# Half of an addition from GpSimd to VectorE, and GpSimd's transfers in twos

## The edit

GpSimd adds the half h = 0 alone; VectorE adds the half h = 1 after its last product of the block, under a semaphore of its own. TensorE waits for the two halves separately, each ahead of the matmuls that read it. GpSimd issues two gathers, two scatters, two gathers, two scatters.

```diff
-        s_vsum = sem("vector_products_added")
+        s_vsum = sem("lower_vector_products_added")
+        s_vsum_hi = sem("upper_vector_products_added")
...
-            def add_products(k, q, h):
-
-                if h == 0:
-                    wait(s_prod, k * STEPS + EV1 + 1)
-                to = prod[:, q, FIRST[EV0] + h, :]
-                pool.tensor_tensor(to, to, prod[:, q, FIRST[EV1] + h, :], ALU.add).then_inc(s_vsum, 1)
+            def add_products(k, q):
+
+                wait(s_prod, k * STEPS + EV1 + 1)
+                to = prod[:, q, FIRST[EV0], :]
+                pool.tensor_tensor(to, to, prod[:, q, FIRST[EV1], :], ALU.add).then_inc(s_vsum, 1)
...
                 if after(k, 1) and (with_gather or k <= NB):
-                    for h in range(2):
-                        add_products(k - 1, 1 - q, h)
+                    add_products(k - 1, 1 - q)
...
-                for t in range(G):
+                for pair in ((0, 1), (2, 3)):
                     if with_gather:
-                        gather(k + 2, q, t)
+                        for t in pair:
+                            gather(k + 2, q, t)
                     if after(k, 2):
-                        scatter(k - 2, q, t)
+                        for t in pair:
+                            scatter(k - 2, q, t)
...
+            def add_products(k, q):
+
+                dve.wait_ge(s_prod, k * STEPS + EV1 + 1)
+                to = prod[:, q, FIRST[EV0] + 1, :]
+                v.tensor_tensor(to, to, prod[:, q, FIRST[EV1] + 1, :], ALU.add).then_inc(s_vsum_hi, 1)
...
                 products(k, q, c, EV1)
                 products(k, q, c, EV2)
+                add_products(k, q)
...
-                pe.wait_ge(s_vsum, (k + 1) * 2)
+                pe.wait_ge(s_vsum, k + 1)
                 to_s(0, w2c[:, 0, :], d[0][:, 0, :], stop=True)
+                pe.wait_ge(s_vsum_hi, k + 1)
                 to_s(1, w2c[:, 1, :], d[0][:, 1, :], stop=True).then_inc(s_contr, 1)
```

## What the kernel has to compute

```python
h = jnp.maximum(_layernorm(x, axis=-1), 0.0)
row, col = src, dst
# fctp_messages(xn = h[col], e), with xn -> xs, xv and e -> es, ev:
s1 = jnp.einsum('ea,eb,abc->ec', xs, es, W1) * (1.0 / np.sqrt(MUL0_N * MUL0_E))
s2 = jnp.einsum('eai,ebi,abc->ec', xv, ev, W2) * (1.0 / (np.sqrt(3.0) * np.sqrt(MUL1_N * MUL1_E)))
out_s = (s1 + s2) * inv_sqrt2
v1 = jnp.einsum('ea,ebi,abc->eci', xs, ev, W3) * (1.0 / np.sqrt(MUL0_N * MUL1_E))
v2 = jnp.einsum('eai,eb,abc->eci', xv, es, W4) * (1.0 / np.sqrt(MUL1_N * MUL0_E))
out_v = (v1 + v2) * inv_sqrt2
tp = jnp.concatenate([out_s, out_v.reshape(out_v.shape[0], -1)], axis=-1)
messages = tp @ Wm + bm
agg = jax.ops.segment_sum(messages, row, num_segments=N_NODES)
upd = jnp.concatenate([h, agg], axis=-1) @ Wu + bu
return x + h + upd
```

## Baseline

| what | before |
|---|---|
| median of three runs | 2,072.17 us |
| profiled execution, its own time | 2,071.15 us |
| span of the profile | 2,069.4 us |
| TensorE (PE) busy | 1,825.2 us, 88% |
| VectorE (DVE) busy | 1,717.0 us, 83% |
| GpSimd (POOL) busy | 1,454.1 us, 70% |
| ScalarE (ACT) busy | 1,275.2 us, 62% |
| granted TensorE clock, mean | 0.958 |
| chain that ended last: PE, DMA, issue, POOL | 33%, 18%, 17%, 15% |

### One profiled run, no edit

One profiled execution on the slowest core, in us unless ns is written; L12 is line 12 of the kernel. 1 busy time (PEld: TensorE's weight loads), 2 busy tenths in 40 slices (PEclk: granted clock), 3 DMA queues, 4 the chain that ended last, 5 costly groups with the idle time before them and its releaser, 6 DMA issues.

```text
span 2069.4 us, 44724 instructions
## 1 busy us (share of the span) xinstructions
PE 1825.2 (88%) x13148; PEld 1081.0 (52%) x13148; DVE 1717.0 (83%) x3276; ACT 1275.2 (62%) x2554; POOL 1454.1 (70%) x1490
## 2 busy tenths in 40 slices
PE   6999999698988988889988989889888899898985
PEld 5888888444444444444444444444444444444443
DVE  7899999398887888888888887888888888888794
ACT  5777777566566666666666566666665566566662
POOL 4455555357777777777777777777777777777775
PEclk9999999799999999999999999999999999999998
DMA  5999999545554555555555555555555555555452
GB/s 174 343 342 314 315 312 301 160 99 107 105 113 100 117 106 108 109 104 111 105 105 107 105 112 102 112 110 108 106 109 109 105 105 107 108 110 105 101 116 34
DMA packets 198776, 290.84 MB, mean 141 GB/s; under 512 B 40834, under 2 KB 123309, under 8 KB 198747
## 3 DMA queue, kind: packets, MB, share of 16 engines
q1 hardware_dynamic: 123256, 226.13, 35.4%
q0 software_dynamic: 75264, 64.28, 22.5%
q10 hardware_dynamic: 226, 0.10, 0.0%
HBM read 107.10 MB, written 106.17 MB: 103 GB/s over the span
## 4 chain that ended last, share of the span: by engine, by line
PE 33%; DMA 18%; issue 17%; POOL 15%; ACT 10%; DVE 3%; SPq 1%; POOLq 1%; ACTq 0%; DVEq 0%
DMA out_rows<-dd_s,row_slot 12%; PE ps L953 11%; POOL out_rows L469 6%; DMA hg<-h_dram,dst_slot 5%; POOL prod L488 5%; POOL hg L459 5%; PE ps L865 3%; PE ps L920 3%; ACT prod L535 3%; PE ps L940 2%; ACT htb L544 2%; PE ps L1004 2%; PE ps L1003 2%; PE ps L867 2%; ACT et_w L548 2%
## 5 line engine op out<-in xcount | busy, mean ns | idle before, releaser
L469 POOL DMA_INDIRECT out_rows<-dd_s,row_slot x392 | 626.5, 1598 | 277.3 <-DMA out_rows<-dd_s,row_slot 164.2
L789 DVE TENSOR_TENSOR prod<-operand,ps 128x1024 f32<-128x1024 f32 x294 | 357.9, 1217 | 246.2 <-PE ps L940 235.7
L784 DVE TENSOR_TENSOR prod<-operand,ps 128x5120 f32<-128x5120 f32 x98 | 537.6, 5485 | 22.9 <-DMA operand<-ht_raw 22.9
L459 POOL DMA_INDIRECT hg<-h_dram,dst_slot x392 | 389.9, 995 | 125.5 <-issue 112.4
L953 PE MATMUL ps<-prod,w1c 128*32 128x512 f32 x1568 | 400.1, 657 | 0.0
L791 DVE TENSOR_TENSOR prod<-operand,ps 128x1024 f32<-128x1024 f32 x294 | 357.3, 1215 | 0.0
L488 POOL TENSOR_TENSOR prod<-prod 128x512 f32<-128x512 f32 x196 | 300.1, 1828 | 21.4 <-DVE prod L791 21.4
L920 PE MATMUL ps<-ident,hg 128*128 128x128 f32 x784 | 122.3, 306 | 177.9 <-DMA hg<-h_dram,dst_slot 177.8
L953 PE MATMUL ps<-prod,w2c 128*32 128x512 f32 x1568 | 268.9, 592 | 0.0
L603 ACT ACTIVATE operand<-ht_raw 32x512 f32<-32x512 f32 x392 | 245.7, 627 | 5.9
L592 ACT ACTIVATE operand<-ps 32x512 f32<-32x512 f32 x392 | 231.8, 591 | 5.9
(11 more groups left out here) (129 smaller groups left out, 3845.7 us busy)
## 6 DMA issues: line engine op xcount, KB each, us to landing
operand<-ht_raw SPq DMA_DIRECT2D x1176, 64.0 KB
h_dram<-prod SPq DMA_DIRECT2D x49, 640.0 KB, 5.3
out_rows<-prod SPq DMA_DIRECT2D x49, 640.0 KB, 3.6
src_rep<-srcf_dram SPq DMA_DIRECT2D x98, 256.0 KB
prod<-in_x SPq DMA_DIRECT2D x27, 640.0 KB, 7.1
prod<-in_x SPq DMA_DIRECT2D x22, 560.0 KB, 5.1
et_dram<-et_w SPq DMA_DIRECT2D x49, 192.0 KB, 5.4
et<-et_dram SPq DMA_DIRECT2D x98, 96.0 KB, 2.0
```

The lines of the kernel that those rows point to most:

```text
L459: pool.indirect_dma_start(out=hg[:, q, t, :], out_offset=None, in_=h_dram, in_offset=bass.IndirectOffsetOnAxis(ap=dst_slot[:, q, t:t + 1], ...
L469: pool.indirect_dma_start(out=out, out_offset=bass.IndirectOffsetOnAxis(ap=row_slot[:, q, t:t + 1], axis=0), in_=dd_s[:, q, t, :], in_offs ...
L784: last = v.tensor_tensor(prod[:, q, f:f + 10, :].rearrange("p (j n) w -> p j n w", j=2), op[:, None, XS:XS + 5, :].to_broadcast(shape), ba ...
L789: v.tensor_tensor(prod[:, q, f:f + 2, :], op[:, XV + i3:XV + i3 + 1, :].to_broadcast([P, 2, W]), banks, ALU.mult)
```

## Timing with the edit

The kernel now needs 9.2% less time.

The kernel takes 1,880.44 us (1,878.72 to 1,881.47), against 2,071.73 us for the kernel before on the same chip: a ratio of 0.9076, 95% interval 0.906 to 0.9092. That is 191.3 us less, or 1.95 us for each of the 98 blocks.

A forecast was written before the change was run, and what follows sets the result against it. GpSimd bounds the kernel; relieved, VectorE and TensorE at 14.6 to 14.9 us come next, with handing over 15.3 us a block for 16.7 us. Over 98 blocks 137 us of 2,072 us go: 1,935 us, range 1,895 to 1,985 us.

The forecast's parts named there:

- GpSimd as the bound before: Edge stage: GpSimd sets the pace with a turn of 16.94 us; TensorE waits for its gathered rows, VectorE for TensorE.
- What the two parts take off GpSimd's turn: GpSimd's turn in the edge stage: one add less and transfers in twos cut about 16.9 us to 14.1 us.
- the covered wait: Third scatter's 2.03 us idle on GpSimd: one more gather before it covers most of this, about 1.3 us a block.
- VectorE's price: VectorE gains an add of 512 columns before the big product: 0.6 us, making 14.6 us a block.
- The handing over: Allowance for VectorE and TensorE passing work to each other: from 14.6 to 14.9 us up to 15.3 us a block.
- TensorE's floor: TensorE's busy time in the edge stage, 14.9 us a block, taken as a next bound close to VectorE's.
- The other side: Slower case: scatters in a row land later and adds collide, block 0.3 us longer, 2,100 us; chance of slower 0.04.

## Review

### Why the prediction was right or wrong

**The main cause of the measured outcome.** Before, GpSimd set the pace of the edge stage with 16.7 us a block; the change brings its own turn down to 14.1 us, and the pace passes to VectorE, which needs 14.72 us with its new addition and runs without a gap (397.47 us busy of 400). 98 x (16.7 - 14.72) = 194 us; measured were 191.3 us (2,071.73 to 1,880.44 us). That VectorE is the new floor was shown by leaving its addition of 0.60 us out: the kernel fell by 54.8 us, 0.56 us a block. With GpSimd's addition left out it took 1,881.32 us, the same. The chain of work that ended last names TensorE and ScalarE (39% and 36%), but the ring that it follows does not hold VectorE's addition, and the block became shorter when that addition was left out.

**GpSimd as the bound before: right.** Either way of relieving GpSimd alone made the kernel faster: transfers in twos alone gave 1,935.57 us, and the split alone gave 1,975.11 us, against 2,072.7 us.

**What the two parts take off GpSimd's turn: right in the sum, in part by luck.** I had taken 1.55 us for the addition and 1.3 us for the covered wait off a turn of 16.9 us, and came to 14.1 us. With VectorE's addition left out, GpSimd's turn is 14.14 us without a wait. The two terms came out otherwise. With the transfers in twos alone a turn is 15.32 us: 1.6 us under the 16.94 us of the turn that I had read, 1.35 us under the mean block of 16.7 us. From 15.32 to 14.14 us, with the same transfers and one addition less, the addition took off 1.2 us, not 1.55 us. Half of 3.10 us was too much, because the record of the two additions (it begins at 1424.11 us) starts 0.55 us before the scatter ahead of them has ended (1424.66 us):

```profile
1423.07 1.59 POOL L469 DMA_INDIRECT out_rows<-dd_s,row_slot  x1 [0.30 <-issue]
```

The third scatter's idle time fell from 2.03 to 0.37 us, because one more gather stands in front of it. That the landing itself got quicker is not shown: 4.92 us passed between the second scatter and the third in the turn read before, and 4.68 us pass after, but after the change the third scatter hardly waits, so that these 4.68 us only bound the landing from above.

**VectorE's price: right.** I had estimated 0.6 us for its addition, from half the columns of a known product; it takes 0.60 us from start to next start. Its busy time was put at 14.0 us a block without it and 14.6 us with it; it is busy for 397.47 us of 400, which is 14.63 us of each 14.72 us. That neither half of the sum comes too late for TensorE was right as well: in 800 us TensorE's matmuls wait only for ScalarE, 21.6 us in all.

**The handing over: wrong, and this is the step that failed.** On top of the fullest engine's 14.6 to 14.9 us I laid 0.4 to 0.7 us for engines that hand over to each other, and came to 15.3 us a block. No row stood behind that term, and it measured 0.1 us: the block is 14.72 us long, VectorE is busy for 14.63 us of it, and its idle time before its vector products fell from 126.5 to 1.4 us in 800 us. The error is 0.58 us x 98 = 57 us, against 55 us between 1,935 and 1,880 us. Counted from VectorE's 14.6 us the handing over is all of it; counted from TensorE's 14.9 us it is 0.4 us, and the rest is that floor. Why so little is lost was not shown: the two buffers of each array may be the reason, but no run took one away.

**TensorE's floor: too high.** I had taken its 14.9 us of busy time a block as a floor near VectorE's. I had seen that part of it ran at a lower clock, and took it whole. The lower clock followed the waits for gathered rows. In the kernel before:

```profile
1206.72 1.09 PE L920 MATMUL ps<-ident,hg 128*128 128x128 f32 x8 [2.71 <-DMA hg<-h_dram,dst_slot]
...
1208.41 1.07 PE L953 MATMUL ps<-prod,w1c 128*32 128x512 f32 x2
...
1212.46 0.60 PE L953 MATMUL ps<-prod,w1c 128*32 128x512 f32 x2
```

After a wait of 2.71 us the granted clock from 1208.40 to 1211.00 us was 0.50 (1.2 GHz), and pairs of matmuls took 1.07 us that take 0.60 us at 2.4 GHz. In the changed kernel the waits are gone, the granted clock in the edge stage is 1.00 where it was 0.96 to 0.97, and TensorE is busy for 389.38 us of 400, which is 14.3 us a block.

**The other side: not seen.** I had named two dangers that would lengthen the block by 0.3 us: two scatters in a row that land later, and two adds that meet on their way to the memory. In the changed kernel the third scatter's idle time is 0.37 us, and the adds do not meet: GpSimd's addition waits for VectorE's product of the component before and has ended (1407.80 us) when VectorE's begins (1408.52 us); in all 54 blocks from 840 to 1640 us 0.71 to 0.73 us lie between them. With the split alone they did meet, VectorE's addition took 1.70 us in the mean, and the kernel was still 97.6 us faster than before.

### What to carry to other kernels

When a bound is lifted, start from the next fullest engine: its busy time per block plus what the change gives it. Here that was 14.6 us, and the block took 14.72 us. A surcharge for handing over needs a row of its own; here it came to 0.1 us. Take the floor of an engine that waits today with care: part of its busy time can be the wait's own after-effect on the clock. Where two transfers that an engine must wait for stand close together, try other work between them before taking work off that engine: here the reordering alone was worth 137 us, the moved addition alone 98 us. And do not take the chain that ended last for the bound without a run that tests it: here it named ScalarE and TensorE in a kernel whose floor was VectorE.

### What the runs showed of the hardware

- VectorE's addition of two operands in SBUF and GpSimd's did not run side by side. With the split of the addition alone, VectorE's took 1,702 ns in the mean, and in all 51 blocks from 840 to 1640 us it ended 0.55 to 0.57 us after GpSimd's; in the changed kernel, where the two do not overlap, it took 685 ns. VectorE's products, with one operand in PSUM, took 1,212 to 1,217 ns in the mean in every kernel, with GpSimd's additions or without. The Trainium skill, "SBUF — State Buffer", section "SBUF: two separate sides", says that whichever of a VectorE operation with two SBUF inputs and a GpSimd operation that reads SBUF starts first holds their shared ports for its whole length, while the other waits. By the end times, the trace agrees that one waits for the other's end; that the first to start wins, the recorded starts do not show: in 5 of the 51 blocks VectorE's addition is recorded to start before GpSimd's, by 0.04 to 0.27 us, and still ends last. In that run VectorE's block of 15.7 us is 14.72 us plus the 1.02 us by which the addition grew; GpSimd's turns take 15.4 to 16.7 us with their waits for the landing. Which of the two would have set the pace without the other was not tried.
- The Trainium skill, "Perfetto Trace Analysis", section "Optimizing Scalar/DVE Operations", says that moving work between these two engines might not help, because of that port. Here it helped even with the collision, by 97.6 us.
- GpSimd's addition of 512 columns is listed with 1.27 us in the changed kernel, where it begins after the scatter ahead of it has ended, and with 1.85 to 1.87 us where its record begins during that scatter, 1.03 to 1.04 us after the scatter's start. With VectorE's addition left out it then ends 1.32 us after the scatter's end (1412.65 to 1413.97 us). Two of them in a row are listed with 3.10 us and end 2.55 us after it (1424.66 to 1427.21 us): about 1.3 us of GpSimd's time for each.
